# Centring the first-layer weights once, so that a layer norm needs only a variance

## What was changed

The mean over outputs is taken off the first-layer weights (ScalarE, with sums that VectorE accumulates while it adds the low-rank product) and off the biases (VectorE, at the start). For the twelve norm halves of y1 in each pair the terms of the mean are gone: VectorE does two statistics and two aggregates and nothing else, GpSimd adds eps and raises to the power, and ScalarE only scales. The four norm halves of x1 keep a mean, now taken from the aggregate.

```diff
             def inverse_std(p, e):
                 s, d = e // 2 % SLOTS, e % 2
                 n = LN_EVENTS * p + e
-                pool.wait_ge(ln_ve, 2 * n + 1)
+                pool.wait_ge(ln_mv, 2 * n + 2)
+                pool.tensor_tensor(ve[:, s, d], mv[:, s, d, :, 1], eps[:, :], ALU.add).then_inc(ln_ve, 1)
+                pool.wait_ge(ln_ve, n + 1)
                 pool.tensor_tensor(rs[:, s, d], ve[:, s, d], minus_half[:, 0:2], ALU.pow).then_inc(ln_rs, 1)
-                pool.wait_ge(ln_ve, 2 * n + 2)
-                pool.wait_ge(ln_rs, n + 1)
-                pool.tensor_tensor(nb[:, s, d], nm[:, s, d], rs[:, s, d], ALU.mult).then_inc(ln_nb, 1)
+                if e < 2 * SLOTS:
+                    pool.wait_ge(ln_nm, 2 * SLOTS * p + e + 1)
+                    pool.wait_ge(ln_rs, n + 1)
+                    pool.tensor_tensor(nb[:, s, d], nm[:, s, d], rs[:, s, d], ALU.mult).then_inc(ln_nb, 1)
...
+            def scale_y1(p, blk, s, d):
+
+                act.wait_ge(ln_rs, LN_EVENTS * p + ln_event(blk + 1, s, d) + 1)
+                for i in range(2):
+                    act.activation(zn[:, s, 2 * d + i, :], bank[2 * s + d][:, i * D:(i + 1) * D], ACT.Identity,
+                                   scale=rs[:, s, d, i:i + 1]).then_inc(zn_ready, 1)
...
             for b in range(BLOCKS):
                 act.activation(w2_hi[:, b], w2[:, b], ACT.Copy).then_inc(w2_round, 1)
+            act.wait_ge(w1_mean, 1)
+            for b in range(BLOCKS):
+                for k in range(NF):
+                    act.activation(w1[:, b, k], w1[:, b, k], ACT.Identity,
+                                   bias=w1_minus_mean[:, b, k:k + 1]).then_inc(w1_centred, 1)
...
                 dve.wait_ge(ln_st, n + 2)
-                dve.scalar_tensor_tensor(nm2[:, s, d], st[:, s, d, :, 1], -1.0, st[:, s, d, :, 4],
-                                         ALU.mult, ALU.subtract).then_inc(ln_mv, 1)
                 for i in range(2):
                     dve.bn_aggr(mv[:, s, d, i, :], st[:, s, d, i, :]).then_inc(ln_mv, 1)
-                dve.wait_ge(ln_mv, 3 * m + 3)
-                dve.tensor_scalar(ve[:, s, d], mv[:, s, d, :, 1], LN_EPS, None, ALU.add).then_inc(ln_ve, 1)
-                dve.tensor_scalar(nm[:, s, d], nm2[:, s, d], 0.5, None, ALU.mult).then_inc(ln_ve, 1)
+                if e < 2 * SLOTS:
+                    dve.wait_ge(ln_mv, n + 2)
+                    dve.scalar_tensor_tensor(nm[:, s, d], mv[:, s, d, :, 0], 2.0, minus_half[:, 0:2],
+                                             ALU.mult, ALU.mult).then_inc(ln_nm, 1)
...
+            dve.wait_ge(bias_in, 16)
+            rows = slice(0, BIAS_ROWS)
+            for b in range(BLOCKS):
+                dve.bn_stats(bias_st[rows, b], bias_f[:, b]).then_inc(bias_mean, 1)
...
+                dve.tensor_scalar(bias_f[:, b], bias_f[:, b], bias_mv[rows, b, 0:1], None,
+                                  ALU.subtract).then_inc(bias_centred, 1)
...
-                dve.tensor_tensor(weight(l).rearrange("p k o -> p (k o)"), bank[l][:, :],
-                                  weight(l).rearrange("p k o -> p (k o)"), ALU.add).then_inc(w_ready, 1)
+                if l % 2 == 1:
+                    dve.tensor_tensor(weight(l).rearrange("p k o -> p (k o)"), bank[l][:, :],
+                                      weight(l).rearrange("p k o -> p (k o)"), ALU.add).then_inc(w_ready, 2)
+                for k in range(NF) if l % 2 == 0 else []:
+                    dve.scalar_tensor_tensor(weight(l)[:, k], bank[l][:, k * D:(k + 1) * D], 1.0, weight(l)[:, k],
+                                             ALU.mult, ALU.add, accum_out=w1_sum[:, l // 2, k:k + 1]).then_inc(w_ready, 1)
+            dve.wait_ge(w_ready, 2 * LAYERS)
+            dve.wait_ge(half_set, 1)
+            dve.tensor_scalar(w1_minus_mean[:, :, :], w1_sum[:, :, :], -1.0 / D, None, ALU.mult).then_inc(w1_mean, 1)
...
                     pe.wait_ge(ones_set, 1)
+                    pe.wait_ge(w1_centred, BLOCKS * NF)
```

More of the change, by code:

```diff
@@ L106, in build @@
         nm = sb("nm", [P, SLOTS, 2, 2])
-        nm2 = sb("nm2", [P, SLOTS, 2, 2])
+        eps = sb("eps", [P, 2])
+        w1_sum = sb("w1_sum", [P, BLOCKS, NF])
+        w1_minus_mean = sb("w1_minus_mean", [P, BLOCKS, NF])
+        bias_st = sb("bias_st", [P, BLOCKS, 6])
+        bias_mv = sb("bias_mv", [P, BLOCKS, 2])
         rs = sb("rs", [P, SLOTS, 2, 2])
@@ L137, in build @@
         gate_tanh = sem("gate_tanh")
+        eps_set, bias_mean, bias_centred = sem("eps_set"), sem("bias_mean"), sem("bias_centred")
+        w1_mean, w1_centred = sem("w1_mean"), sem("w1_centred")
         bias_rounded, bias_rest, bias_set = sem("bias_rounded"), sem("bias_rest"), sem("bias_set")
@@ L148, in build @@
         tok_ps, x1_ready = sem("tok_ps"), sem("x1_ready")
-        ln_st, ln_mv, ln_ve, ln_rs, ln_nb = sem("ln_st"), sem("ln_mv"), sem("ln_ve"), sem("ln_rs"), sem("ln_nb")
+        ln_st, ln_mv, ln_nm, ln_ve, ln_rs, ln_nb = sem("ln_st"), sem("ln_mv"), sem("ln_nm"), sem("ln_ve"), sem("ln_rs"), sem("ln_nb")
         zn_ready = sem("zn_ready")
@@ L308, in _ @@
             pool.memset(ones[:, :], 1.0).then_inc(ones_set, 1)
+            pool.memset(eps[:, :], LN_EPS).then_inc(eps_set, 1)
             pool.memset(q_wide[:, 0].rearrange("p f h s -> p (f h s)"), 0.0).then_inc(wide_zero, 1)
@@ L316, in _ @@
             pool.wait_ge(half_set, 1)
+            pool.wait_ge(eps_set, 1)
             pool.wait_ge(gate_tanh, 1)
@@ L338, in _, with normalise_x1 @@
             act.dma_start(vec[:, :, :, :], vec_d).then_inc(vec_in, 16)
-            def normalise(p, e, src):
-                s, d = e // 2 % SLOTS, e % 2
-                act.wait_ge(ln_nb, LN_EVENTS * p + e + 1)
+            def normalise_x1(p, s, d):
+                act.wait_ge(ln_nb, 2 * SLOTS * p + ln_event(0, s, d) + 1)
                 for i in range(2):
-                    act.activation(zn[:, s, 2 * d + i, :], src(s, d, i), ACT.Identity,
+                    act.activation(zn[:, s, 2 * d + i, :], x1[:, s, 2 * d + i, :], ACT.Identity,
                                    bias=nb[:, s, d, i:i + 1], scale=rs[:, s, d, i:i + 1]).then_inc(zn_ready, 1)
[L348 to L352, removed]
+            def scale_y1(p, blk, s, d):
[3 more added lines that the diff above has]
+                                   scale=rs[:, s, d, i:i + 1]).then_inc(zn_ready, 1)
             def evacuate_intra(p, u):
@@ L410, in pair @@
                         for d in range(2):
-                            normalise(p, ln_event(0, 0, d), from_x1)
+                            normalise_x1(p, 0, d)
                     if T < u < T + 1 + NF:
                         evacuate_h(p, 0, u - T - 1)
-                normalise(p, ln_event(0, 1, 0), from_x1)
+                normalise_x1(p, 1, 0)
                 if more:
                     centre_queries(p + 1, 0, 0)
-                normalise(p, ln_event(0, 1, 1), from_x1)
-                normalise(p, ln_event(1, 0, 0), from_y1)
+                normalise_x1(p, 1, 1)
+                scale_y1(p, 0, 0, 0)
                 evacuate_h(p, 1, 0)
-                normalise(p, ln_event(1, 0, 1), from_y1)
+                scale_y1(p, 0, 0, 1)
                 for blk in range(BLOCKS):
@@ L425, in pair @@
                         if blk + s < BLOCKS:
-                            normalise(p, ln_event(blk + 1 + s, 1 - s, 0), from_y1)
+                            scale_y1(p, blk + s, 1 - s, 0)
                             if more and e in (0, 2, 3):
@@ L431, in pair @@
                                 spread_values(p + 1, 0, range(e // 4, e // 4 + 1))
-                            normalise(p, ln_event(blk + 1 + s, 1 - s, 1), from_y1)
+                            scale_y1(p, blk + s, 1 - s, 1)
                         if more and e in (1, 2):
@@ L454, in bias_part @@
                 act.activation(bias_rows[32 * j:32 * j + 1], bias_h[32 * j:32 * j + 1], ACT.Copy).then_inc(bias_set, 1)
-            act.wait_ge(bias_in, 16)
+            act.wait_ge(bias_centred, BLOCKS)
             act.wait_ge(bias_set, 1)
@@ L474, in _ @@
             bias_part(2)
-            act.wait_ge(w_ready, LAYERS)
+            act.wait_ge(w_ready, 2 * LAYERS)
             act.wait_ge(bias_set, 4)
@@ L536, in statistics @@
                 s, d = e // 2 % SLOTS, e % 2
-                m = LN_EVENTS * p + e
-                n = 2 * m
+                n = 2 * (LN_EVENTS * p + e)
                 for i in todo:
@@ L654, in _ @@
             dve.memset(bias_rows[:, :, :].rearrange("p b d -> p (b d)"), 0.0).then_inc(bias_set, 1)
+            dve.wait_ge(bias_in, 16)
+            rows = slice(0, BIAS_ROWS)
+            for b in range(BLOCKS):
+                dve.bn_stats(bias_st[rows, b], bias_f[:, b]).then_inc(bias_mean, 1)
+            for b in range(BLOCKS):
+                dve.wait_ge(bias_mean, BLOCKS)
+                dve.bn_aggr(bias_mv[rows, b], bias_st[rows, b]).then_inc(bias_mean, 1)
+            for b in range(BLOCKS):
```

(5 more changed lines are left out.)

## What the kernel has to compute

```python
def _qlora_linear(x, q, scale, bias, la, lb):
    w = _dequant(q, scale)
    base = jnp.einsum('btd,od->bto', x, w) + bias
    lora = jnp.einsum('btr,or->bto', jnp.einsum('btd,rd->btr', x, la), lb)
    return base + lora

def _layernorm(x, g, b):
    mu = jnp.mean(x, axis=-1, keepdims=True)
    var = jnp.mean(jnp.square(x - mu), axis=-1, keepdims=True)
    return (x - mu) * jax.lax.rsqrt(var + EPS) * g + b

h = x
for blk in range(3):
    y = _qlora_linear(h, ...)          # first layer of the block: y1
    y = _layernorm(y, ln_gamma[blk], ln_beta[blk])
    y = jax.nn.gelu(y, approximate=False)
    y = _qlora_linear(y, ...)          # second layer
    h = y + h

x = x + tanh(g_xattn) * retention(_layernorm(x), ctx, ctx)      # 8 batches of 512 tokens, 256 wide, 16 heads
x = x + tanh(g_ffn) * ffn(_layernorm(x))
```

## The kernel as it stood

| what | before |
|---|---|
| median of 3 runs | 418.86 us (418.42 to 419.57) |
| the profiled execution's own time | 419.62 us, span 417.8 us |
| TensorE busy | 359.4 us (86%) |
| VectorE busy | 307.5 us (74%) |
| ScalarE busy | 212.3 us (51%) |
| GpSimd busy | 236.2 us (57%) |
| granted TensorE clock, mean | 0.996 |

### Profiler output for the unedited kernel

How to read it: one execution, slowest core, us unless ns; L and a number is a source line. 1 busy time by engine, 2 the same in 40 slices (tenths; PEclk the granted TensorE clock), 3 DMA queues, 4 the chain that set the end, 5 groups by cost and what they waited for, 6 DMA issues and landing times.

```text
span 417.8 us, 10293 instructions
## 1 busy us (share of the span) xinstructions
PE 359.4 (86%) x4152; PEld 249.3 (60%) x4152; DVE 307.5 (74%) x827; ACT 212.3 (51%) x391; POOL 236.2 (57%) x289
## 2 busy tenths in 40 slices
PE   0452799888998999889998999799998999999984
PEld 0231255666777555667777555667776455777762
DVE  0799576888856777889766777889676777567655
ACT  4546203376777413377677303476777303565561
POOL 6799602678888204688789005588789001235430
PEclk9999999999999999999999999999999999999998
DMA  8962303020030333110030513200030600000002
GB/s 255 385 143 51 50 5 104 5 100 0 0 52 0 54 102 104 47 57 1 2 50 0 125 32 104 86 17 2 4 48 2 150 5 3 3 0 2 0 2 100
DMA packets 17373, 23.51 MB, mean 56 GB/s; under 512 B 1837, under 2 KB 14253, under 8 KB 16942
## 3 DMA queue, kind: packets, MB, share of 16 engines
q1 hardware_dynamic: 16592, 22.03, 19.4%
q10 hardware_dynamic: 734, 0.83, 0.7%
HBM read 14.46 MB, written 4.19 MB: 45 GB/s over the span
## 4 chain that ended last, share of the span: by engine, by line
PE 44%; DVE 31%; POOL 12%; issue 4%; ACT 4%; DMA 3%; SPq 0%; DVEq 0%; ACTq 0%; POOLq 0%
PE bank L707 14%; POOL rs L264 6%; PE bank L741 5%; DVE st L540 5%; POOL u_lo L273 5%; PE bank L760 4%; PE bank L764 3%; DMA tab<-in_tables 3%; PE bank L851 3%; PE bank L832 3%; PE bank L814 3%; DVE h L609 3%; PE bank L806 2%; DVE xstat L496 2%; DVE minus_mean L501 2%
## 5 line engine op out<-in xcount | busy, mean ns | idle before, releaser
L264 POOL TENSOR_TENSOR rs<-ve,minus_half 128x2 f32<-128x2 f32 x64 | 53.7, 840 | 138.1 <-DVE nm L551 136.0
L707 PE MATMUL bank<-q_wide,kT 128*64 128x512 f32 x256 | 70.1, 622 | 7.4 <-DVE w L671 7.4
L345 ACT ACTIVATE zn<-bank,nb,rs 128x256 f32<-128x256 f32 x96 | 49.1, 561 | 40.6 <-POOL nb L267 40.6
L806 PE MATMUL bank<-w,h 128*128 128x256 f32 x192 | 56.3, 380 | 0.0
L540 DVE BATCH_NORM_STATS2 st<-bank 128x6 f32<-128x256 f32 x96 | 36.4, 422 | 26.8 <-PE bank L814 26.4
L359 ACT ACTIVATE u_exact<-bank 128x256 f32<-128x256 f32 x32 | 12.3, 384 | 86.2 <-PE bank L741 86.2
L569 DVE TENSOR_TENSOR shared<-bank,const 128x512 f32<-128x512 f32 x64 | 43.9, 687 | 16.3 <-PE bank L707 16.0
L814 PE MATMUL bank<-w,h 128*128 128x256 f32 x192 | 53.9, 379 | 0.0
L232 POOL TENSOR_TENSOR k_prod<-ctx,tab 128x512 f32<-128x512 f32 x32 | 42.1, 1315 | 15.0 <-DMA ctx<-in_ctx 15.0
L741 PEld LDWEIGHTS bank<-shared,v_chunk 128*32 128x32 f32 x1024 | 17.4, 110 | 54.3 <-DVE shared L569 30.1
L377 ACT ACTIVATE u_hi<-bank,vec 128x512 fp32r<-128x512 f32 x48 | 34.8, 775 | 18.7 <-PE bank L832 18.7
(11 more groups left out here) (75 smaller groups left out, 735.7 us busy)
## 6 DMA issues: line engine op xcount, KB each, us to landing
x<-in_x SPq DMA_DIRECT2D x8, 512.0 KB, 3.7
ctx<-in_ctx SPq DMA_DIRECT2D x8, 512.0 KB, 4.8
q_wide<-qT SPq DMA_DIRECT2D x64, 64.0 KB, 2.4
out<-zn SPq DMA_DIRECT2D x8, 512.0 KB, 4.5
tab<-in_tables SPq DMA_DIRECT2D x2, 1024.0 KB, 11.0
shared<-in_scales SPq DMA_DIRECT2D x2, 768.0 KB
x<-in_qweights SPq DMA_DIRECT2D x1, 1024.0 KB, 14.0
zn<-in_qweights SPq DMA_DIRECT2D x1, 512.0 KB, 14.0
```

Source lines behind the costliest of these rows:

```text
L264: pool.tensor_tensor(rs[:, s, d], ve[:, s, d], minus_half[:, 0:2], ALU.pow).then_inc(ln_rs, 1)
L345: act.activation(zn[:, s, 2 * d + i, :], src(s, d, i), ACT.Identity, bias=nb[:, s, d, i:i + 1], scale=rs[:, s, d, i:i + 1]).then_inc(zn_re ...
L707: last = pe.matmul(bank[i % 2][c * C:(c + 1) * C, :], kT[:, s, f, cols], q_wide[:, s, f, :, cols], start=True, stop=True)
L806: pe.matmul(out, hT[s][:, 0, t * P:(t + 1) * P], w1[:, blk, 0, :], start=False, stop=False, skip_group_check=True)
```

## Timing with the edit

Change in run time: -2.9%.

| | before | after |
|---|---|---|
| median | 418.64 us (418.39 to 419.57, 4 runs) | 406.73 us (405.38 to 406.91, 4 runs) |
| the profiled execution | span 417.8 us | 406.88 us, span 405.1 us |
| TensorE busy | 359.4 us (86%) | 356.7 us (88%) |
| VectorE busy | 307.5 us (74%) | 273.7 us (68%) |
| ScalarE busy | 212.3 us (51%) | 205.4 us (51%) |

The ratio is 0.9705, with a 95% interval of 0.9678 to 0.9731: 12 us faster, twice the 6 us that were predicted.

The account below looks back on a forecast made before the run. The prediction took the FFN steps' chain of waits through VectorE's statistics, GpSimd's power and its half of u to bound the kernel: 418.9 - 5.3 - 1.5 + 0.8 = 412.9 us, predicted as 413.0 us, between 409.5 and 416.5.

Parts of the forecast that it names:

- The path in the FFN steps: In each of 24 FFN steps, TensorE's last second-layer matmuls wait for GpSimd's half of u, queued behind the norm's power.
- the price of about 0.25 us a step: FFN steps: 0.33 us net off the chain, partly given back because the power ends only after VectorE's half of u.
- VectorE's saved 0.33 us: FFN steps: 0.16 us for the mean term and 0.17 us for eps off VectorE, expected to be partly given back.
- 0.22 us times 24 steps, about 5.3 us: FFN steps: gain taken per step, below the counted 0.25 us since short gaps win only the gap, over all steps.
- the ceiling: FFN steps: gain limited by TensorE's idle time before the last second-layer matmuls, 8.6 us over 20 steps, 0.43 us each.
- The norms of x1 change by nothing: Norms of x1: no gain or loss was counted for them.
- About 1.5 us more at the starts of the FFN stages and in the last step: FFN stage starts and last step: a further gain of about 1.5 us, as both norm halves lie on the chain there.
- about 0.8 us more: Prologue: weight additions on the chain, 3.08 us for five, become shorter operations with sums, three layers in two pieces each.
- the centring of the biases and ScalarE's work on the weights would be hidden: Prologue: bias centring fits ahead of the tables' arrival, ScalarE's work on weights under the first retention stage.
- The danger named: Norms: new add and power both lose the port to VectorE's half of u, nothing won, 420 us; slower given 0.03.

## Afterwards

### Why the prediction had the direction right and the size wrong

The main cause of the 12 us: small operations went that stood in GpSimd's and VectorE's queues ahead of work that TensorE waited for. One is GpSimd's multiply behind the power in the norms of y1 (with it alone put back the kernel took 414.8 us, against 406.7 after the change and 418.8 before it). The others are VectorE's operations for the mean term, of which the norms of y1 lost both and the norms of x1 have one left of two (with both put back everywhere, and nothing else, it took 412.2 us). The third part, eps on GpSimd instead of VectorE, gave nothing: with eps back on VectorE the kernel took 404.3 us. The shares don't add up exactly, since whichever part ends last hides some of the others: with all of VectorE's operations back it took 413.9 us, 7.2 us more, where the mean's alone gave 5.5 and eps alone was 2.4 less.

By stages, from one trace of each kernel, the 12.7 us between the two spans are: 10.7 less in the five intervals between the six steps of each pair's FFN stage, 3.8 less where the norms of x1 end, 1.15 more before the first score, and 0.6 more in the rest.

Point by point:

- **The path in the FFN steps was named rightly.** TensorE's last second-layer matmuls wait for GpSimd's half of the rest of u (the correction that GpSimd and VectorE each compute half of), which stands in GpSimd's queue behind the power of the first norm half. Their wait fell from 8.6 to 1.5 us.
- **In the steps of the last pair, where GpSimd prepares nothing for a next pair, the price of about 0.25 us a step came near by luck.** Measured were 0.33 us, from 8.13 to 7.80. The prediction had GpSimd's side come out even, the multiply and a handover gone against a new add and a handover, and the gain come from VectorE. It was the other way round. With the multiply put back these steps took 8.05 us, so that most of the gain was its; with all of VectorE's operations back they stayed at 7.80 to 7.81, so that VectorE's saved 0.33 us were given back in full, not in part. The new add costs nothing there, since the power behind it waits for VectorE's half of u in any case.
- **The main step that failed is "0.22 us times 24 steps, about 5.3 us".** The five intervals from a pair's first to its sixth step shortened by 10.7 us over the four pairs, 0.53 us each. Three readings were wrong in it. First, TensorE waited for GpSimd's half of u in 20 steps and not in 24: in the sixth step of a pair it didn't, before or after. Second, 8.6 us of idle time over these 20 steps were taken as TensorE's loss and so as the ceiling. Each of these matmuls is recorded as 0.40 us long, but in a run the next one starts after 0.23 us, so in front of a gap 0.16 us of the loss is counted as work. From the first second-layer matmul to the end of the last takes 3.25 us without a gap; before the change it took 3.59 in the last pair and up to 4.2 us in others. Over the 20 steps the loss was 11.9 us, and 2.8 us after: 9.1 us were won where 5.3 were counted. Third, the small operations were priced in the last pair, where no work for a next pair runs. In the other pairs GpSimd prepares keys and queries in that stretch, and VectorE's short operations wait for it.
- **"The norms of x1 change by nothing" failed too.** That put at nothing a term that measured 3.8 us. The norms of x1 kept one of their three small VectorE operations. Before, in each of the three pairs with a next one, the last of these norms had an operation held by GpSimd's work on keys, and TensorE waited up to 1.3 us, 3.7 us in all, for the evacuation of the scores behind it. After the change this wait is gone. From a pair's last score to its first first-layer matmul the kernel took 20.4 us over the four pairs, and 16.6 after. With all of VectorE's operations back it was 20.5, with those of the mean alone 19.3, with only GpSimd's multiply back 16.6.
- **"About 1.5 us more at the starts of the FFN stages and in the last step" came out in sum, in one of its two places.** The wait for the second half of z in front of the last step went from 0.80 to 0.39 us in the second pair; the 10.7 us of the five intervals are the 9.1 above and 1.6 here. At the starts, from the first first-layer to the first second-layer matmul, the norms of y1 won nothing: 43.4 us over the four pairs before, 43.6 after.
- **The prologue's "about 0.8 us more" was not found.** The additions took 3.9 us where they had taken 3.7, and with all centring left out the kernel took 406.1 us, within the spread of 406.7. That the centring of the biases and ScalarE's work on the weights would be hidden fits this. The first score came 1.15 us later in the trace after, but 0.8 us later with the centring left out as well; where that comes from stays open.
- **The danger named, that the new add and the power both wait for VectorE's half of u, is real but small.** The add took 0.55 us in place of 0.20 in six of its 64 places, where VectorE is late. With eps back on VectorE the kernel was about 2 us faster; how much of that is this delay no run separates.

The gap in front of the last three matmuls of a step, in the kernel before: the third row starts 0.56 us after the second, 0.33 us later than in a run, and only 0.17 us are counted as idle.

```profile
378.29 0.40 PE L845 MATMUL bank<-u_hi,w_lo 128*128 128x512 f32 x1
378.52 0.39 PE L851 MATMUL bank<-u_lo,w_hi 128*128 128x512 f32 x1
379.08 0.97 PE L851 MATMUL bank<-u_lo,w_hi 128*128 128x512 f32 x3 [0.17 <-POOL u_lo L273]
```

Two rows show what a short VectorE operation met before the change, from the timeline of the kernel before:

```profile
218.87 0.42 DVE L545 SCALAR_TENSOR_TENSOR nm<-st 128x2 f32<-128x2 f32 x1
...
378.01 1.05 DVE L550 TENSOR_SCALAR ve<-mv 128x2 f32<-128x2 f32 x1
```

Both compute two elements for each partition, and take 0.16 and 0.17 us where GpSimd is idle. The first ends as GpSimd's work on keys does (218.56 and 0.72 us long), the second as GpSimd's half of u does (377.74 and 1.29 us long). The Trainium skill, SBUF — State Buffer, section "Who interferes with whom", states that a VectorE instruction with two SBUF inputs contends with a GpSimd instruction that reads SBUF, and that one in a 2-port mode, which `tensor_scalar` can enter, contends with GpSimd too and whichever was issued first blocks the other. By that rule a short operation can wait for the whole of GpSimd's, and the traces agree, with 1.05 us for an operation of 0.17. The aggregates have one SBUF input, and the same section states that such an instruction outside the 2-port modes does not contend; they took their 0.25 us at 366.65 us after the change although GpSimd's half of u ran from 366.42 to 367.71.

### What to carry to other kernels

Price an operation in every kind of step it occurs in, not in the cleanest one, and look at what a neighbour that shares a port runs at that moment: a two-element operation can cost the length of the neighbour's. Measure a bottleneck engine's loss as the length of a stretch against the same stretch without a gap, since idle time between records leaves a part out. When a change has several parts, put each back alone, and look in which stage the time comes back: here putting two parts back cost 8.1 and 5.5 us, part of the second in norms that were said to change by nothing, and the third part was better undone by 2.4 us of the medians.

### What the runs showed of the hardware that was not expected

- Of several short VectorE operations in a row it is mostly the first after GpSimd's start that is held, whichever it is, the aggregates excepted. Before, the add of eps took 501 ns on average and the first mean term 195; with the multiply away, GpSimd's half of u started earlier and met the mean term, and they took 210 and 497 ns. The rows, of the kernel before and then of the kernel with all of VectorE's operations back (busy us, mean ns):

```profile
L550 DVE TENSOR_SCALAR ve<-mv 128x2 f32<-128x2 f32 x64 | 32.0, 501 | 2.2
L545 DVE SCALAR_TENSOR_TENSOR nm<-st 128x2 f32<-128x2 f32 x64 | 12.5, 195 | 2.2
```

```profile
L560 DVE SCALAR_TENSOR_TENSOR nm<-st 128x2 f32<-128x2 f32 x64 | 31.8, 497 | 2.2
L565 DVE TENSOR_SCALAR ve<-mv 128x2 f32<-128x2 f32 x64 | 13.5, 210 | 2.2
```

- ScalarE's two passes over y1 take 1.02 us with a bias read from SBUF, before the change, and 0.84 us without one, after it (scale from SBUF in both); the means of one are 561 and 470 ns over 96 passes, 91 ns apart. The Trainium skill, ScalarE: Activation LUTs, section "What ACT_TABLE_LOAD costs", states that each such per-partition pointer operand adds about 93 ns; the traces agree.
